# Two cross-attention items run interleaved at the end of each phase, with first feed work ahead of the last output product

**Profiler page.** How to read it: one execution, slowest core, us unless ns; L and a number is a source line. 1 busy time by engine, 2 the same in 40 slices (tenths; PEclk the granted TensorE clock), 3 DMA queues, 4 the chain that set the end, 5 groups by cost and what they waited for, 6 DMA issues and landing times.

```text
span 412.7 us, 15132 instructions; the slowest of 8 cores (409.4 to 412.7 us)
## 1 busy us (share of the span) xinstructions
PE 358.3 (87%) x5934; PEld 288.7 (70%) x5934; DVE 264.6 (64%) x882; ACT 206.6 (50%) x537; POOL 83.4 (20%) x164
## 2 busy tenths in 40 slices
PE   7789978879978898789999999998778887988786
PEld 6666656668855665569999989866556776756576
DVE  6678867656889887863542533578765447886741
ACT  6425544435635454356556656545443453454354
POOL 5332131121412131210100201012220131221200
PEclk9979989989999999999999999999998999999999
DMA  4553444600344466400000101022220013232100
GB/s 101 116 131 73 109 102 99 166 2 2 90 116 107 117 168 161 125 2 2 2 2 2 40 7 34 10 65 48 48 65 9 2 44 75 48 67 46 41 2 28
DMA packets 61634, 25.49 MB, mean 62 GB/s; under 512 B 50555, under 2 KB 57212, under 8 KB 61564
## 3 DMA queue, kind: packets, MB, share of 16 engines
q1 hardware_dynamic: 60732, 24.26, 24.4%
q10 hardware_dynamic: 832, 0.26, 0.3%
HBM read 10.08 MB, written 0.26 MB: 25 GB/s over the span
## 4 chain that ended last, share of the span: by engine, by line
issue 73%; POOL 14%; PE 6%; DVE 2%; DMA 1%; ACT 1%; ACTq 0%; SPq 0%; POOLq 0%; DVEq 0%
POOL PARTS L542 5%; POOL XB L537 5%; POOL RSTD L531 4%; PE OB L1684 2%; DMA W<-weights 1%; PE T L1670 1%; PE MB L1660 1%; POOL GATE L612 1%; PE OB L1650 1%; ACT PT L1276 0%; DVE XN L662 0%; PE A L1483 0%; PE A L1459 0%; DVE PT L962 0%; DVE CXN L678 0%
## 5 line engine op out<-in xcount | busy, mean ns | idle before, releaser
L698 DVE TENSOR_REDUCE NEGM<-S 128x4 f32<-128x308 f32 (+1 forms) x144 | 79.2, 570 | 10.5 <-PE S L1543 6.5
L531 POOL TENSOR_TENSOR RSTD<-VE,NHALF 128x1 f32<-128x1 f32 x55 | 30.1, 548 | 186.8 <-DVE VE L656 186.5
L1221 ACT ACTIVATE PTC<-T 77x512 f32<-77x512 f32 x72 | 38.8, 589 | 50.5 <-PE T L1611 50.5
L1221 ACT ACTIVATE PT<-T 128x512 f32<-128x512 f32 x72 | 39.2, 596 | 31.9 <-PE T L1578 17.2
L705 DVE RECIPROCAL REC<-OB 128x128 f32<-128x128 f32 x36 | 34.3, 954 | 26.8 <-PE OB L1650 26.4
L542 POOL TENSOR_TENSOR PARTS<-QK,PARTS 128x256 bf16<-128x256 f32 x36 | 24.1, 670 | 128.0 <-ACT PARTS L1263 128.0
L1276 ACT ACTIVATE PT<-T,COL 128x128 f32<-128x128 f32 x112 | 32.1, 370 | 21.6 <-PE T L1670 21.6
L1684 PE MATMUL OB<-W,PT 128*128 128x128 f32 x264 | 35.7, 278 | 2.4 <-ACT PT L1276 1.7
L1670 PE MATMUL T<-XT,W 128*128 128x128 f32 x272 | 36.1, 277 | 0.0
L662 DVE TENSOR_SCALAR XN<-X,MV,RSTD 128x128 f32<-128x128 f32 x55 | 25.0, 454 | 15.9 <-POOL RSTD L531 14.9
L1684 PEld LDWEIGHTS OB<-W,PT 128*128 128x128 f32 x264 | 32.1, 192 | 3.4 <-ACT PT L1276 2.2
(11 more groups left out here) (179 smaller groups left out, 677.1 us busy)
## 6 DMA issues: line engine op xcount, KB each, us to landing
QKS<-PARTS SPq DMA_DIRECT2D x212, 64.0 KB, 2.0
W<-weights SPq DMA_DIRECT2D x31, 256.0 KB, 4.0
X<-x SPq DMA_DIRECT2D x1, 320.0 KB, 3.5
ROW<-rows SPq DMA_DIRECT2D x1, 320.0 KB, 3.2
TILE<-tiles SPq DMA_DIRECT2D x1, 320.0 KB, 3.3
QKS<-PARTS ACTq DMA_DIRECT2D x4, 64.0 KB, 2.1
ROW<-rows SPq DMA_DIRECT2D x1, 256.0 KB, 3.0
out<-X SPq DMA_DIRECT2D x4, 64.0 KB, 1.6
```

The costliest lines, as they stand in the source:

```text
L531: nc.gpsimd.tensor_tensor(RSTD[:, p:p + 1], VE[:, p:p + 1], NHALF[:, :], ALU.pow).then_inc(sem["x_rstd"], 1)
L698: nc.vector.tensor_reduce(neg_part(it, 0)[:, u % 2, u // 2:HH:2], S_BANK[u % 2][:, 0:4 * it.keys].rearrange("p (h k) -> p h k", h=4), AX.X ...
L1221: nc.scalar.activation(probs(it)[0:it.keys, 4 * u:4 * u + 4, :].rearrange("p h s -> p (h s)"), T_BANK[u % 2][0:it.keys, :], ACT.Exp, scale ...
```

**Old kernel.**

| what | value |
|---|---|
| time, median of 3 runs | 414.11 us (413.77 to 415.31) |
| profiled execution | 414.62 us; span of its slowest core 412.7 us |
| spans of the 8 cores | 409.4 to 412.7 us |
| busy: TensorE, VectorE, ScalarE, GpSimd | 358.3 (87%), 264.6 (64%), 206.6 (50%), 83.4 us (20%) |
| granted TensorE clock | 0.979 to 0.987 |

**Reference program.**

```python
for l in range(4):
    h = ln(x);  x = x + softmax(mask(q(h) @ k(h).T) * scale) @ v(h) @ Wo + bo     # self, 128 keys
    h = ln(x);  x = x + softmax(q(h) @ k(ctx).T * scale) @ v(ctx) @ Wo + bo       # cross, 77 keys
    h = ln(x);  x = x + feed[l](h)                                                # geglu, moe, relu, gelu
# layer 1 uses ln(ctx) as its context; layer 2's self attention has a mask chosen by a router on batch 0
```

**Modification.** In each of the four cross phases, the last two items (`u` and `v`; `w` is the one ahead of them) get a program of their own, `tail`, on TensorE, VectorE and ScalarE. The first turned pair of `v` goes to the banks S0 and S1, which no `far` item uses there, and is issued between the two pairs of `u`; the sums of `v` go to S0 and its V products to S1. The first feed item's first product (for the GEGLU, the gate product) is issued ahead of the output product of `v`. Of the filler products, six remain in a tail. In layer 1 the first expert uses the banks T0 and T1 first, and the logits and routing of the last item come behind the second expert's first product. The statistics of the context move to other places within the first tail, and its normalisation and turning into the first GEGLU item's step.

```diff
 
+        TAILS = [it.n - 1 for it in ITEMS if it.kind == "cross" and item(it.n + 1).feed]
+        BEHIND = [u + 2 for u in TAILS]
+
+
 ...
             return S_BANK[0] if it.n % 2 else T_BANK[1]
+
+        def expert_bank(it, e):
+
+            if it.n in BEHIND:
+                return (*T_BANK, *S_BANK)[e % 4]
+            return (*S_BANK, *T_BANK)[e % 4]
 
         def x_bank(it):
 ...
                     if n != RELIEVED:
                         root(it)
-                if n == CONTEXT_AT:
+                if n == CONTEXT_AT + 1:
                     pool.wait_ge(sem["c_eps"], 1)
                     nc.gpsimd.tensor_tensor(CRSTD[:, :], CVE[:, :], NHALF5[:, :], ALU.pow).then_inc(sem["c_rstd"], 1)
 ...
                                         AX.X, ALU.max, negate=True).then_inc(sem["max_read"], 1)
 
-            def reciprocals(it):
+            def reciprocals(it, bank=O_BANK):
                 wait(dve, *all_to("sums_done", it.n))
 ...
+
+            def weigh(it, bank=M_BANK):
                 wait(dve, *all_to("pv_done", it.n))
                 wait(dve, *all_to("rec_ready", it.n))
                 wait(dve, *all_to("o_psum", it.n - 1))
-                nc.vector.tensor_tensor(AT[:, :], M_BANK[:, S:2 * S], REC[:, :], ALU.mult).then_inc(sem["att_ready"], 1)
+                nc.vector.tensor_tensor(AT[:, :], bank[:, S:2 * S], REC[:, :], ALU.mult).then_inc(sem["att_ready"], 1)
 
 ...
+            def tail(n):
+                w, u, v = item(n - 1), item(n), item(n + 1)
+                new_u, new_v = AFTER[n - 1], AFTER[n]
+                for k in range(2):
+                    split_maxima(v, k)
+                finish(w)
+                moments(new_u, 0)
+                copy_maxima(v)
+                moments(new_u, 1)
+                moments(new_u, 2)
+                normalise(new_u)
+                if n == CONTEXT_AT:
+                    context_moments()
+                reciprocals(u)
+                weigh(u)
+                if n == CONTEXT_AT:
+                    context_variances()
+                finish(u)
+                if kind_is(new_u, "moe"):
+                    top_two(new_u)
+                reciprocals(v, S_BANK[0])
+                for k in range(3):
+                    moments(new_v, k)
+                weigh(v, S_BANK[1])
+                if kind_is(new_u, "moe"):
+                    turned_coefficients(item(n + 2))
+                normalise(new_v)
+                finish(v)
+                if kind_is(new_u, "moe"):
+                    coefficients(item(n + 3))
+                    top_two(new_v)
+                    turned_coefficients(item(n + 3))
+
             for n in STEPS:
+                if n in TAILS:
+                    tail(n)
+                    continue
+                if n - 1 in TAILS:
 ...
                 new, prev = AFTER.get(n - 1), AFTER.get(n - 2)
                 if kind_is(cur, "moe"):
                     add_expert_biases(cur)
+                    if n in BEHIND:
+                        coefficients(item(n + 2))
 ...
@@ -1111,7 +1163,8 @@
                     if lag and split and together and k < 2:
                         split_maxima(split, k)
                     if k == lag:
-                        finish(old)
+                        if n not in BEHIND:
+                            finish(old)
 ...
+                if n == CONTEXT_AT + 2:
+                    context_normalise()
 ...
-                if n == CONTEXT_AT:
-                    context_moments()
-                if n == CONTEXT_AT + 1:
-                    context_normalise()
 ...
-            def exps(it, u):
+            def exps(it, u, banks=T_BANK):
 ...
-                                     T_BANK[u % 2][0:it.keys, :], ACT.Exp, scale=scale).then_inc(sem["exp_done"], 1)
+                                     banks[u % 2][0:it.keys, :], ACT.Exp, scale=scale).then_inc(sem["exp_done"], 1)
 ...
-                    bank, slot = (*S_BANK, *T_BANK)[e % 4], e % 4
+                    bank, slot = expert_bank(it, e), e % 4
 ...
+            def tail(n):
+                u, v = item(n), item(n + 1)
+                for k in range(4):
+                    exps(u, k)
+                exps(v, 0, S_BANK)
+                exps(v, 1, S_BANK)
+                turned(AFTER[n - 1])
+                exps(v, 2)
+                exps(v, 3)
+                if v.layer != 2:
+                    feed_table(item(n + 2))
+                turned(AFTER[n])
+
             for n in STEPS:
+                if n in TAILS:
+                    tail(n)
+                    continue
+                if n - 1 in TAILS:
+                    continue
 ...
-                if cur and cur.att and nxt and nxt.feed and nxt.layer != 2:
-                    feed_table(nxt)
 ...
+            def turned_pair_stacks(it, u, banks=T_BANK):
+
+                if banks is S_BANK:
+                    wait(pe, *all_to("max_read", it.n))
+                elif it.n - 1 in TAILS:
+                    wait(pe, *all_to("exp_done", it.n - 1))
+                else:
+                    wait(pe, *at("exp_done", it.n, u))
                 for i in range(4):
                     for a in range(2):
-                        nc.tensor.matmul(T_BANK[a][0:it.keys, i * S:(i + 1) * S], stack_of(it, u + a, i, 1, it.keys),
+                        nc.tensor.matmul(banks[a][0:it.keys, i * S:(i + 1) * S], stack_of(it, u + a, i, 1, it.keys),
                                          stack_of(it, u + a, i, 0, S), start=i == 0, stop=False, skip_group_check=True)
 
 ...
-            def sums(it, r):
-
-                if r == 0:
+            def sums(it, r, bank=O_BANK):
+
+                if r == 0 and bank is O_BANK:
 
                     wait(pe, *all_to("x_added", it.n - 1))
                     wait(pe, *all_to("y_read", it.n - 1))
                 wait(pe, *at("exp_done", it.n, r + 1))
                 for j in range(4):
-                    last = nc.tensor.matmul(O_BANK[4 * DH * j:4 * DH * (j + 1), 0:S], ONES32[:, r, :],
+                    last = nc.tensor.matmul(bank[4 * DH * j:4 * DH * (j + 1), 0:S], ONES32[:, r, :],
                                             probs(it)[:, 4 * r + j, :], start=r == 0, stop=r == 3, skip_group_check=True)
                 if r == 3:
                     last.then_inc(sem["sums_done"], 1)
 ...
-            def probs_times_v(it):
+            def probs_times_v(it, bank=M_BANK):
                 wait(pe, *all_to("v_ready", it.n))
 ...
-                        last = nc.tensor.matmul(M_BANK[4 * DH * j:4 * DH * (j + 1), S:2 * S], V32[:, it.slot, 4 * j + r, :],
+                        last = nc.tensor.matmul(bank[4 * DH * j:4 * DH * (j + 1), S:2 * S], V32[:, it.slot, 4 * j + r, :],
 ...
             def project_out(it):
                 wait(pe, *all_to("att_ready", it.n))
+                if it.n - 1 in TAILS:
+                    wait(pe, *all_to("x_added", it.n - 1))
                 nc.tensor.matmul(O_BANK[:, D:2 * D], AT[:, :], att_w(it, 3), start=True, stop=True).then_inc(sem["o_psum"], 1)
 ...
+            def tail(n):
+                w, u, v, feed = (item(n + k) for k in (-1, 0, 1, 2))
+                new_u, new_v = AFTER[n - 1], AFTER[n]
+                turned_pair(u, 0)
+                if out_later(w):
+                    project_out(w)
+                turn_maxima(v)
+                turned_pair_stacks(v, 0, S_BANK)
+                turned_pair(u, 2)
+                turned_pair_picks(v, 0, S_BANK)
+                sums(u, 0)
+                sums(u, 1)
+                turn_x(new_u)
+                keep_busy(6, M_BANK, 3 * S)
+                sums(u, 2)
+                sums(u, 3)
+                turned_pair(v, 2)
+                probs_times_v(u)
+                sums(v, 0, S_BANK[0])
+                sums(v, 1, S_BANK[0])
+                project(new_u)
+                project_out(u)
+                sums(v, 2, S_BANK[0])
+                sums(v, 3, S_BANK[0])
+                probs_times_v(v, S_BANK[1])
+                routes(n)
+                if feed.kind == "geglu":
+                    start_geglu(feed)
+                elif feed.kind == "ffn":
+                    start_ffn(feed)
+                else:
+                    start_feed(feed)
+                    fc1(feed, expert_bank(feed, 0), 0, "fc1_psum")
+                project_out(v)
+                turn_x(new_v)
+
             for n in STEPS:
+                if n in TAILS:
+                    tail(n)
+                    continue
+                if n - 1 in TAILS:
+                    continue
 ...
-                if n == CONTEXT_AT + 2:
-
-                    wait(pe, *all_to("max_read", n))
-                    pe.wait_ge(sem["c_normed"], SLOTS)
-                    turn_context(S_BANK[0], CXN, "cn_psum")
 ...
-                    if nxt and nxt.att:
-                        turn_maxima(nxt)
-                    else:
-                        wait(pe, *all_to("max_read", n))
+                    turn_maxima(nxt)
```

(58 more changed lines are left out.)

**After the run.** Change in run time: -1.3%.

The changed kernel took 409.48 us (median of 4 runs, 407.3 to 410.98) against 414.35 us before; the ratio is 0.9867, 95% interval 0.9838 to 0.9896. By the interval of the ratio that is 4.3 to 6.7 us faster, where 13 us were forecast, and the time lies above the range. All times, ratios and means of this document are taken over executions in the fast state. The profiled execution took 407.3 us.

A forecast was written before the change was run, and what follows sets the result against it. TensorE was taken to bound most stages, but not a cross phase's end; 9.6 us for three phases plus 5.6 us for the first made 15.2, less 2 us for new waits: 13 us faster, 401 us, range 396.5 to 406.5.

The forecast's parts named there:

- 3.2 us for each of the other three: Second to last cross phases: feed starts 3.2 us earlier, read in the last, assumed for the others; 9.6 us in all.
- 2 us for new waits: All phases, above all the mixture of experts taking over routing work: 2 us may return as waits of in-order engines.
- TensorE goes straight into the feed: End of second to last cross phases: TensorE runs on into the feed, so the savings lie on the path, 9.6 us.
- the term for the first phase: First cross phase: 3.2 us as elsewhere plus 2.4 of 4.65 us for context work moved into the feed phase, 5.6 us.
- The last item's wait for exponentials of 1.34 us and most filler products: Last cross phase, TensorE: 1.34 us of wait and about 1.9 us of filler go, some 3.2 us.
- The claim that the feed product covers the reciprocal and the weighing: End of a cross phase: first feed product, about 1.0 us, covers reciprocal and weighing ahead of the output product.

**Why the prediction was wrong in size, though right in direction.**

The kernel became 4.3 to 6.7 us faster by the interval; 13 us had been forecast, as 5.6 us for the first cross phase and 3.2 us for each of the other three, less 2 us for new waits. Over all cores the mean fell by 6.0 us in one set of runs and by 7.1 us in another. Measured in these means, the first phase is worth 3.5 us, the second nothing, the third and last together 3.8 us. The step that failed first of all is that TensorE goes straight into the feed, so that all time saved up to the first feed product lies on the path; the term for the first phase was too large besides.

**The main cause of the measured gain** is that the last two items of a cross phase overlap. The time from the weighing of the last but one item to that of the last fell from 6.18 to 2.95 us in the last phase. With the interleaved order in the first phase alone the kernel took 411.64 us; with it in the first, third and last it took 407.42 us, against 414.3 us before. The last item's wait for exponentials of 1.34 us and most filler products vanished, as forecast.

**The largest part of the shortfall is the second phase**, forecast at 3.2 us and worth nothing. With the order of before put back in that phase alone the kernel took 407.42 us, and with the new order 409.48 us in one set of runs and 407.83 us in another. The cross phase itself gained 2.7 us there. But the routing work that was moved into the first expert item put two sets of gate coefficients on VectorE ahead of the first mix, which frees the bank that the third expert's output product writes. TensorE stood still for 2.49 us. With only the order on VectorE changed, coefficients behind the first two mixes, the wait was gone and the kernel took 404.44 us beside 407.83 us for the changed one on the same chip. The forecast had named this place and set 2 us aside for all new waits; this one alone cost 3.1 us in the means over all cores and 3.4 us in the medians. Without it the kernel lies inside the forecast range of 396.5 to 406.5 us, but still 3 us above the forecast of 401 us, for the reasons below.

VectorE had 2.7 us of coefficients that could wait in front of a mix of 0.35 us that could not. The Trainium skill, "PSUM — Partial Sum Buffer", section "Engine vs sequencer instructions", calls the queue of VectorE strictly first in, first out. The traces agree: the mix, ready from 179.76 us, started at 183.97 us, right behind the second set of coefficients.

**The yardstick for the other phases was wrong.** The forecast measured to the first feed product, taking it that TensorE goes straight on from there. Counted from the last but one item's first pair, that product did come 3.8 us sooner in the last phase, 8.35 against 12.17 us. But its reader on ScalarE stood behind a turned input for which ScalarE waited 3.00 us, and TensorE then waited 0.83 us for the one that hangs on the last weighing, by way of output product, residual, moments and normalisation. From the last weighing to the end it took 11.8 us before and 12.0 us after, and 12.0 us with the feed product put behind the output product, at 407.63 us in all. With that order TensorE waited 1.01 us for the weighing and the end did not come later. The claim that the feed product covers the reciprocal and the weighing was true of TensorE's own time and void for the kernel's.

**The price of interleaving was left out.** The last but one item's weighing came 0.8 us later in the third and last phase. By the order of the products, the last item's first pair now stands among its own, and its V products stand behind the last item's second pair. The sum for such a phase is 3.2 us gained, 0.8 lost, 0.2 lost behind the last weighing: 2.2 us by the trace, about 2 us by the difference of two kernels. In the third phase five of eight cores gave back another 0.5 to 1 us, at full clock, waiting for a transfer in the next self attention; before the change none did, and the cause stays open.

**The first phase was over-sized.** Its 8.75 us against 4.10 us from the last item's second pair to the feed were read on one core. That core's sums took 1.67 us and its V products 1.95 us there, against 1.08 and 1.06 us in the last phase, at a granted clock of 0.59; a core at whole clock took 7.53 us for the same stretch. So 1.2 us of the difference of 4.65 us was half clock and was counted as context work. Between the weighings of the last two items the core at whole clock took 7.1 us, the other seven 7.6 to 8.6 us. The phase gained 3.8 us where the clock was whole, and with only this phase changed the mean over the cores fell by 3.5 us, not 5.6. The half clock that the seven cores had there before was gone after, but it did not raise the clock of the whole: the mean granted clock of all cores was 0.983 before, and 0.982 and 0.984 in the two sets of the changed kernel.

**The clock adds to the spread.** A half-clock stretch falls on some cores and not on others, and the slowest core is the time. In the stall in the first expert item 9 of 24 profiled cores dropped to half clock (a window's clock of 0.88 instead of 1.00) and in the kernel without the stall 0 of 16. The Trainium skill, "TensorE: Matmul & The Clock Gate", section "HAM oscillation — how this bites in real kernels", ties such drops to waits between bursts of products in a matmul kernel. These counts point the same way, though the waits there are longer than the 2.5 us here, and 15 of the 24 cores had the same wait of 2.5 us and kept their clock. With both kernels run side by side, the stretch behind the phase's last weighing was 2.7 us shorter without the gap (93.8 against 96.5 us), and a core with a drop took 1.5 us more than one without; three of eight had one, 0.6 us in the mean. The two make up the 3.3 us by which the stretch's mean fell.

With the new order in the first phase alone the gain was 3.5 us in the mean over the cores but only 2.3 us in the slowest (1.4 to 3.3 us by the interval), because the slowest core lay 3.2 us above the mean there, against 2.3 us before. Open is why the cores lay further apart.

**What to carry to other kernels.**

Measure a change at the event that what follows hangs on, here the last weighing, not at the first instruction of the next phase on the busiest engine: an early product whose reader stands in another queue behind a late item gained nothing here. When work is moved into a phase that keeps TensorE full, list each engine's queue there and put first what frees a bank. And before a stretch is priced as work, read the same stretch on a core that had its full clock.

**What the runs showed of the hardware.**

Half-clock stretches of TensorE move with the program's gaps and strike cores unevenly. In the profiled executions of the changed kernel and its variants single cores of one program ran from 398.7 us at a mean clock of 0.996 to 405.8 us at 0.979 (the kernel with the feed product behind), 7.1 us apart with the same instructions, while the whole change is worth 6 us. A wait of 2.5 us, with one of 0.5 to 0.6 us some 5 us ahead of it, was followed by such a drop on 9 of 24 cores; the product behind the wait took 2.05 us on core 1, against 1.13 us on core 3, which had no drop. With the wait gone, 0 of 16 cores dropped there.
